# Moving a bias load to another queue and reordering the opening of a two-layer attention kernel

### What is the reference?

```python
# layer 0                                       # layer 1 (on the output of layer 0)
g     = g_w @ x + g_b                           theta = theta_w @ z + theta_b
theta = theta_w @ x + theta_b                   phi   = phi_w @ z + phi_b
phi   = phi_w @ x + phi_b                       attn  = softmax(theta^T phi / sqrt(C))
y     = (theta^T phi / N) @ g^T                 f     = z @ attn^T
z     = x + out_w @ y^T + out_b                 out   = z + conv1_w @ f + conv1_b
```

### What does the change do?

The broadcast load of pg_b (the bias of phi and g, spread over 128 partitions) moves from ScalarE's queue, where it stood second, to SyncE's queue, behind the two halves of image 0 and ahead of w. On TensorE, the two weight transposes move ahead of job R and the product U^T ahead of job A; image 1's four first phi/g chunks, before three ahead of R and one ahead of A, are now two behind A and two behind the products for u. On VectorE the bias add of these chunks moves from behind the copy of TP to behind the first low part of t.

```diff
-PG_AHEAD = 3
+PG_AHEAD = 2
...
         def _(sp):
             for half in range(HALVES):
                 sp.dma_start(X[:, 0, columns(half)], x[0, :, columns(half)]).then_inc(first_loaded[half], 16)
+            sp.dma_start(pg_b[:, :], pg_bias.broadcast_to([C, C])).then_inc(pg_b_loaded, 16)
             sp.dma_start(w[:, :], weights[:, 0:2 * C]).then_inc(w_loaded, 16)
...
-            pe.wait_ge(x_loaded[1], 16)
-            phi_g_chunks(1, numer, 0, slice(0, PG_AHEAD))
+            pe.wait_ge(identity_ready, 2)
+            pe.wait_ge(w_loaded, 16)
+            nc.tensor.transpose(turned[:, 0:C], w[:, W_T:W_T + C], identity[:, :])
+            nc.tensor.transpose(turned[:, C:2 * C], w[:, W_P:W_P + C], identity[:, :]).then_inc(tp_ready, 1)
             pe.wait_ge(pad_ready, 2)
             pe.wait_ge(wi_padded, 1)
             pe.wait_ge(wi_loaded, 16)
             job_R(0)
-            pe.wait_ge(identity_ready, 2)
-            pe.wait_ge(w_loaded, 16)
-            nc.tensor.transpose(turned[:, 0:C], w[:, W_T:W_T + C], identity[:, :])
-            nc.tensor.transpose(turned[:, C:2 * C], w[:, W_P:W_P + C], identity[:, :]).then_inc(tp_ready, 1)
-            phi_g_chunks(1, numer, 0, slice(PG_AHEAD, CHUNKS_PER_HALF)).then_inc(first_pg, 1)
-            job_A(0)
             pe.wait_ge(tp_copied, 1)
             UT_bank, u_bank = turned[:, BANK:BANK + C], turned[:, 2 * C:2 * C + 3]
             nc.tensor.matmul(UT_bank, T_w, P_w, start=True, stop=True).then_inc(ut_ready, 1)
+            job_A(0)
+            pe.wait_ge(x_loaded[1], 16)
+            phi_g_chunks(1, numer, 0, slice(0, PG_AHEAD))
...
             nc.tensor.matmul(u_bank[:, 2:3], theta_b.broadcast_to([C, C]), phi_b,
                              start=True, stop=True).then_inc(u_ready, 1)
+            phi_g_chunks(1, numer, 0, slice(PG_AHEAD, CHUNKS_PER_HALF)).then_inc(first_pg, 1)
             pe.wait_ge(u_lo, 1)
...
             act.dma_start(pg_w[:, :], pg_weights).then_inc(pg_w_loaded, 16)
-            act.dma_start(pg_b[:, :], pg_bias.broadcast_to([C, C])).then_inc(pg_b_loaded, 16)
             act.dma_start(wi[0:CI, :], inner).then_inc(wi_loaded, 16)
...
             nc.vector.tensor_copy(TP[:, :], turned[:, 0:2 * C]).then_inc(tp_copied, 1)
-            dve.wait_ge(first_pg, HALVES + 1)
-
-            dve.wait_ge(aux_ready, aux_after(0, "MT"))
-            copy_pg(numer[:, :], 0, first_pg_copied)
             dve.wait_ge(ut_ready, 1)
...
             first_t_low(0)
+            dve.wait_ge(first_pg, HALVES + 1)
+            copy_pg(numer[:, :], 0, first_pg_copied)
             first_z_low(2)
```

### Where does the old version spend its time?

How to read it: one execution, slowest core, us unless ns; L and a number is a source line. 1 busy time by engine, 2 the same in 40 slices (tenths; PEclk the granted TensorE clock), 3 DMA queues, 4 the chain that set the end, 5 groups by cost and what they waited for, 6 DMA issues and landing times.

```text
span 166.8 us, 2608 instructions
## 1 busy us (share of the span) xinstructions
PE 161.6 (97%) x965; PEld 135.1 (81%) x965; DVE 127.9 (77%) x217; ACT 93.6 (56%) x178; POOL 68.0 (41%) x79
## 2 busy tenths in 40 slices
PE   7999999999999999999999999999999999999994
PEld 7875787777888887888788887888788888888893
DVE  1335697999888877788888888688889888888612
ACT  3024477778557546537556655447576666665710
POOL 1016673487102295262415287251525252830420
DMA  4700221000000010000000010000000101000111
GB/s 139 207 0 27 102 58 68 0 2 4 2 0 0 4 63 0 0 0 6 0 0 32 30 67 0 0 0 0 0 6 2 63 2 64 0 0 0 63 67 63
DMA packets 2829, 4.76 MB, mean 29 GB/s; under 512 B 448, under 2 KB 1280, under 8 KB 2816
## 3 DMA queue, kind: packets, MB, share of 16 engines
q1 hardware_dynamic: 2304, 4.39, 7.4%
q10 hardware_dynamic: 512, 0.20, 0.7%
HBM read 2.49 MB, written 2.10 MB: 28 GB/s over the span
## 4 chain that ended last, share of the span: by engine, by line
PE 85%; DVE 7%; DMA 3%; ACT 2%; issue 1%; SPq 0%; POOL 0%; ACTq 0%; DVEq 0%; POOLq 0%
PE numer L347 23%; PE turned L327 15%; PE ring L231 9%; PE ring L233 8%; PE ring L232 8%; PE aux L293 4%; DMA X<-x_dram 3%; DVE negmax L720 3%; PE aux L354 3%; PE aux L243 2%; PE aux L237 2%; PE aux L231 2%; PE aux L233 2%; PE aux L232 2%; DVE P L728 1%; PE ring L490 1%
## 5 line engine op out<-in xcount | busy, mean ns | idle before, releaser
L877 POOL TENSOR_SCALAR shift<-negmax,rho 128x1 f32<-128x1 f32 x32 | 26.8, 837 | 69.9 <-DVE negmax L720 68.0
L720 DVE TENSOR_REDUCE negmax<-ring 128x1 f32<-128x1024 f32 x32 | 39.2, 1224 | 14.9 <-PE ring L233 14.6
L552 ACT ACTIVATE PT_hi<-turned 128x512 fp32r<-128x512 f32 x62 | 33.6, 594 | 14.9 <-PE turned L327 14.8
L544 ACT ACTIVATE P<-ring,shift 128x1024 f32<-128x1024 f32 x32 | 35.8, 1117 | 10.8 <-POOL shift L877 10.5
L735 DVE TENSOR_TENSOR PT_lo<-turned,PT_hi 128x512 fp32r<-128x512 f32 x62 | 39.7, 682 | 0.6 <-ACT PT_hi L552 0.4
L327 PE MATMUL turned<-identity,P 128*128 128x128 f32 x256 | 33.4, 273 | 0.0
L327 PEld LDWEIGHTS turned<-identity,P 128*128 128x128 f32 x256 | 29.7, 141 | 3.1
L231 PE MATMUL ring<-Z_hi,t_hi 128*128 128x512 f32 x64 | 26.7, 418 | 0.4 <-ACT P L544 0.3
L728 DVE TENSOR_SCALAR P<-P,rden 128x1024 f32<-128x1024 f32 x32 | 24.5, 766 | 1.1
L233 PE MATMUL ring<-Z_lo,t_hi 128*128 128x512 f32 x64 | 25.3, 395 | 0.0
L232 PE MATMUL ring<-Z_hi,t_lo 128*128 128x512 f32 x64 | 25.2, 394 | 0.0
(11 more groups left out here) (119 smaller groups left out, 202.2 us busy)
## 6 DMA issues: line engine op xcount, KB each, us to landing
out_dram<-result SPq DMA_DIRECT2D x7, 256.0 KB, 2.0
X<-x_dram SPq DMA_DIRECT2D x3, 512.0 KB, 4.3
X<-x_dram SPq DMA_DIRECT2D x2, 256.0 KB, 4.0
out_dram<-result SPq DMA_DIRECT2D x1, 192.0 KB, 1.9
w<-weights_dram SPq DMA_DIRECT2D x1, 128.0 KB, 5.2
wi<-inner_dram ACTq DMA_DIRECT2D x1, 64.2 KB, 5.6
pg_w<-pg_weights_dram ACTq DMA_DIRECT2D x1, 64.0 KB, 3.3
pg_b<-pg_bias_dram ACTq DMA_DIRECT2D x1, 64.0 KB, 5.2
```

The costliest lines, as they stand in the source:

```text
L544: nc.scalar.activation(P[:, n % P_BUFFERS, :], ring[:, n % 2, :], ACT.Exp, bias=shift[:, t:t + 1], accum_out=den[:, t:t + 1]).then_inc(pro ...
L552: nc.scalar.activation(PT_hi[:, group % GROUPS, half_chunks(half), k * TILE:(k + 1) * TILE], turned[:, columns(half)].rearrange("p (j r) - ...
L720: nc.vector.tensor_reduce(negmax[:, t:t + 1], ring[:, n % 2, :], AX.X, ALU.max, negate=True).then_inc(max_ready, 1)
L877: nc.gpsimd.tensor_scalar(shift[:, t:t + 1], negmax[:, t:t + 1], rho[:, b % 2, t:t + 1], rho[:, b % 2, t:t + 1], ALU.subtract, ALU.add).th ...
```

### How fast was the old version?

| what | value |
|---|---|
| time, median of 3 runs | 168.57 us (168.36 to 168.85) |
| profiled execution: time, span | 168.62 us, 166.8 us |
| TensorE matmul (PE) busy | 161.6 us, 97% |
| VectorE (DVE) busy | 127.9 us, 77% |
| ScalarE (ACT) busy | 93.6 us, 56% |
| GpSimd (POOL) busy | 68.0 us, 41% |
| chain that ended last | PE 85%, DVE 7%, DMA 3%, ACT 2% |
| granted clock of TensorE | 1.0 |
| pg_b, issue to landing | 5.2 us |
| w, issue to landing | 5.2 us |
| image 0 (two halves), issue to landing | 4.0 us median |

### What happened to the run time?

The kernel needs nearly the same time, 0.41% less.

| | before | changed |
|---|---|---|
| time, median of 6 runs each | 168.66 us (168.34 to 168.85) | 167.87 us (167.64 to 168.09) |
| ratio | | 0.9959, 95% interval 0.9949 to 0.9969 |
| profiled execution: time, span | 168.62 us, 166.8 us | 168.03 us, 166.2 us |
| product MT ends | 8.75 us | 8.37 us |
| first queries start | 13.63 us | 12.89 us |

The account below looks back on a forecast made before the run. TensorE was taken to bound nearly the whole kernel (97% of the span), after a chain through ScalarE and VectorE in the first 18 us. 168.57 - 0.40 + 0.2 - 0.1 = 168.27, with holes closing better 168.2 us; range 167.7 to 168.8.

Parts of the forecast that it names:

- A small gain from the new order: TensorE before job R: only two transposes stay there, so R starts at about 9.14 instead of 9.54 us, 0.40 earlier.
- the loss that it gave back: TensorE after u's products: two image-1 chunks need some 0.2 us more than the wait there, costing 0.2 us.
- the gain of the load: Start of the kernel: without pg_b beside it, image 0's second half may land earlier; 0.1 us counted as gained.
- that hole: TensorE's wait of 0.35 us for u, after u's products, where two of the image-1 chunks go.
- The two chunks in front of Z: TensorE behind job A: two image-1 chunks, four passes of about 0.55 us, fill the wait for AT.
- the bias add moved between two VectorE steps: VectorE: numer's bias add, 0.68 us, just fits a hole of 0.75 us.
- the window up to 6.6 us: Bias adds at the start: pg_b may land as late as about 6.6 us at no cost; expected between 6.2 and 6.9.
- what the chain gains there: Gain in the first 18 us should carry to the end, as later stages keep TensorE full with unchanged work.
- The rival: pg_b lands at 7.2 us, both bias adds run 0.6 us later, time 169.0 us; chance of slower 0.16.

### Why was the prediction right about the time, and where its terms were off?

The prediction was 168.2 us, in a range of 167.7 to 168.8; measured were 167.87 us against 168.66, a ratio of 0.9959. The time lies in the range, toward its lower end. The forecast gain was 0.37 us, and the medians show 0.79 us, in a second comparison (167.88 against 168.50) 0.62 us, so about twice as much. A gain over 0.3% had a chance of 0.40 and a change within 0.3% the larger one, 0.44; by the ratio the gain is 0.41%. A small gain from the new order was forecast for the right reason. It came out too small because two of its terms were off, the loss that it gave back and the gain of the load.

**The main cause is the new order of TensorE's work.** With pg_b's load left on its old queue and only the order changed, the kernel took 168.20 us beside 168.58 and, in a second comparison, 168.11 beside 168.50: 0.38 and 0.39 us. That is about half of the 0.79 us and two thirds of the 0.62 us. From the end of MT to the first queries there are 4.88 and 4.89 us in the two profiles of the old order and 4.52 or 4.53 in all seven of the new one, 0.36 us less, whatever the loads did. The mechanism was read rightly: three chunks of image 1 (0.94 us for six passes) stood between MT's product and job R, and only the two transposes stand there now. The prediction put the gain at 0.40 us. Job R itself gained 0.33 us, as it starts 0.46 us behind the end of MT's product instead of 0.79, and the copy AT behind it 0.36 us; R starts 0.14 us behind the end of MT's copy, where the prediction took 0.07.

**The step that failed: "they need some 0.2 us more than that hole, so 0.2 us is given back".** Nothing was given back. The two chunks ahead of the queries were priced at 0.55 us against an idle time of TensorE's matmuls of 0.35 us. But that idle time counts from the modelled end of the matmul before. What the four passes occupy is seen in the weight loads. In the kernel before, u's last product, u's copy and the queries' first weight load were:

```profile
12.90 0.30 PEld L401 LDWEIGHTS turned<-bias 128*128 128x128 f32 x2
...
13.33 0.16 DVE L775 TENSOR_SCALAR U<-turned 128x3 f32<-128x3 f32 x1 [0.40 <-PE turned L401]
...
13.60 0.19 PEld L231 LDWEIGHTS turned<-Z_hi,UT_hi 128*128 128x128 f32 x1 [0.40 <-issue]
```

In the changed kernel the chunks' weight loads run from 12.38 to 12.91 us, the queries' first load comes at 12.86, and the queries' first matmul starts 0.15 us after u's copy, as before. From the first weight load of u's last product to that of the queries (12.16 to 12.86, before 12.90 to 13.60) there are 0.70 us with the chunks and 0.70 without them. From the first load of the chunks to that of the queries are 0.48 us, in a gap that the weight loads show as 0.40 us and in which their ends overlap.

**The two chunks in front of Z, and the bias add moved between two VectorE steps.** Predicted to be free, and they were: Z started 0.74 us earlier, the whole lead at that point, and behind the bias add VectorE still waited 0.16 us for ScalarE.

**The load, predicted at 0.1 us.** The prediction let image 0's second half land 0.1 us earlier. In the profile of the changed kernel it took 3.5 us to land instead of 4.9, so that TensorE no longer stopped for it (until 6.13 us before), and the product MT ended 0.38 us earlier. pg_b landed at 6.32 us, inside the window up to 6.6 us that the prediction called free. That window was worked out with the second half still late; with it early, the bias adds wait for pg_b alone, and with pg_b put third on ScalarE's queue, where it landed at 6.67 us, MT ended at 8.71 us instead of 8.37. But the 0.38 us are one draw of landings that wander: in a second profile of the same kernel MT ended at 8.62 us. With only the load moved the kernel took 168.78 us beside 168.58 (ratio 1.0007, 0.9993 to 1.0020), its profile showing pg_w late by half a microsecond at the start and a loss of about 0.2 us near 133 us, and in the new order the load is worth 0.23 us by medians (167.88 against 168.11), with overlapping intervals. Of the 0.79 us of the first comparison 0.41 are left when the 0.38 of the order, measured in another one, are taken off. So the load's net share is nothing that the times show in the old order and about 0.2 to 0.4 us in the new one. Why it differs with the same loads stays open.

**That the later stages carry on "what the chain gains there" held only in part.** With the order alone the lead carried (0.50 us at the first queries, 0.59 us at 136 us). In the changed kernel 0.20 us of the lead is lost near 133 us, where one idle stretch of ScalarE is 0.28 us longer; the same is seen in both its profiles and in that of the load alone. The cause of that stretch isn't shown.

**The rival**, pg_b landing at 7.2 us with a time of 169.0 us, didn't come with the change, but its mechanism was shown: with a second spread load beside it pg_b landed at 7.67 us and the kernel took 169.26 us.

**Queues.** The Trainium skill, "DMA: Bandwidth & Descriptors", section "Issuing engines are not separate DMA queues", says that loads issued by different engines run on the same 16 DMA engines and interleave. The traces agree: an additional load on ScalarE's queue made w on SyncE's queue land 6.3 us after its issue instead of 4.6.

### What carries over to other kernels?

Price a piece of filler work on TensorE by the spacing of its weight loads, and the hole by the gap between the weight loads around it, not by the matmuls' busy time and idle time: here that turned a forecast loss of 0.2 us into none. Work in front of a step of a serial chain costs what of it outlasts the wait that it covers (here 0.33 of 0.94 us, as MT's copy ran under it), and work that ends within such a wait costs nothing. Where landings of loads wander by half a microsecond, one profile doesn't tell what a load's place is worth; judge it from repeated times, and judge the order of the work from a stretch that starts behind the loads.

### What did the runs show that was not expected?

- A load of 64 KB that reads the same 512 bytes 128 times, added to the changed kernel as second on ScalarE's queue, delayed what was issued behind it on both queues: on SyncE's queue pg_b from 6.32 to 7.67 us and w by 1.7 us in its time to land, on its own queue wi by 2.9 us (6.6 instead of 3.7). The kernel took 169.26 us, beside 168.58 for the kernel before, where without that load it is the faster of the two (167.87 against 168.66).
- Image 0's second half took 4.7 to 5.8 us to land in the three profiles in which pg_b stands second on ScalarE's queue and w right behind image 0 on SyncE's, and 3.4 to 4.0 us in the six others, one of which has another spread load in pg_b's old place (3.7) and one w right behind image 0 (4.0). What of the two loads holds it up isn't settled.
- pg_w, the first load of its queue, took 3.2, 3.4, 3.7 and 3.8 us to land in the four profiles where wi stands right behind it, and 3.2 or 3.3 us in the five others. With wi moved away to the other queue it was among the 3.3, but that kernel's time, 167.74 against 167.88 us, doesn't separate the two.
- A single idle stretch of ScalarE near 131 us, 0.28 us longer than usual, comes and goes with the number of loads that ScalarE issues in the first 3 us. Three profiles of three have it with three such loads, none of six with another number. What connects the two isn't shown.
